# Layer norms applied on ScalarE, their scale and bias made on GpSimd, in a two-block decoder

## What was changed

`ln_halves` (DVE) is the statistics and, besides, the sum of the two half means times -0.5. `ln_scales` (POOL) takes the power and multiplies by that, which gives the bias. `ln_finish` (ACT) applies the norm, one activation with scale and bias for each sequence. In the first and last norm DVE also takes over the residual sum from POOL. In the linear projection the work on gamma and beta moves one step later; in the expert MLP the last steps of the second norm do, the tile O gets a second buffer, and the order of POOL's and DVE's parts is another. ACT's code is written out without a loop in these stages.

```diff
 
+def paired(step):
+    return lambda i, q, on: step(2 * i + q, q, on)
+
...
-def ln_stats(dve, m, s, g, p, n, src, eps):
+def ln_stats(dve, m, s, g, p, n, src, eps, halves=False):
...
+    if halves:
+        dve.tensor_tensor(m.sm[:, p, 0:n], m.sm[:, p, 0:n], m.c("minus_half")[:, 0:n], ALU.mult)
...
+def ln_halves(dve, m, s, g, p, n, src, eps):
+    dve.wait_ge(*s.nmean(g - 1))
+    ln_stats(dve, m, s, g, p, n, src, eps, halves=True)
+
+
+def ln_scales(pool, m, s, g, p, n):
+    rstd_on(pool, m, s, g, p, n)
+    pool.wait_ge(*s.rstd(g + 1))
+    pool.tensor_tensor(m.nm[:, p, 0:n], m.sm[:, p, 0:n], m.rv[:, p, 0:n], ALU.mult).then_inc(s.nmean.sem, 1)
+
+
+def ln_finish(act, m, s, g, p, n, src, dst):
+    act.wait_ge(*s.nmean(g + 1))
+    for j in range(n):
+        last = act.activation(dst(j), src(j), ACT.Identity, bias=m.nm[:, p, j:j + 1], scale=m.rv[:, p, j:j + 1])
     return last
...
-            def step(k, p, on):
-                if on[0] and add is not None:
-                    pool.wait_ge(*s.xn_ready(k - 1))
-                    pool.tensor_tensor(m.XN2[:, p], m.X[:, dyn(k * G, G), :], add[:, dyn(k * G, G), :],
-                                       ALU.add).then_inc(s.summed.sem, 1)
-                if on[1]:
-                    rstd_on(pool, m, s, k - 1, 1 - p, G)
-            pipeline(pool, NG, 2, step)
+            def step(g, p, on):
+                pool.wait_ge(*s.xn_ready(g - 1))
+                ln_scales(pool, m, s, g, p, G)
+            pipeline(pool, NG, 1, step)
 
-            def step(k, p, on):
-                if on[0]:
-                    if add is not None:
-                        dve.wait_ge(*s.summed(k + 1))
-                    ln_stats(dve, m, s, k, p, G, tiles(k, p)[1], 1e-5)
-                if on[1]:
-                    x, src = tiles(k - 1, 1 - p)
-                    ln_apply(dve, m, s, k - 1, 1 - p, G, src, x).then_inc(s.xn_ready.sem, 1)
-            pipeline(dve, NG, 2, step)
-
-        if keep_to is not None:
-            @block.scalar
-            def _(act):
-                def step(g, p, on):
+            def step(g, p, on):
+                if add is not None:
+                    dve.wait_ge(*s.xn_ready(g - 1))
+                    dve.tensor_tensor(m.XN2[:, p], m.X[:, dyn(g * G, G), :], add[:, dyn(g * G, G), :],
+                                      ALU.add).then_inc(s.summed.sem, 1)
+                    dve.wait_ge(*s.summed(g + 1))
+                ln_halves(dve, m, s, g, p, G, (lambda j: x(g, j)) if add is None else (lambda j: m.XN2[:, p, j, :]), 1e-5)
+        @block.scalar
+        def _(act):
+            def step(g, p, on):
+                ln_finish(act, m, s, g, p, G, (lambda j: x(g, j)) if add is None else (lambda j: m.XN2[:, p, j, :]),
+                          lambda j: x(g, j)).then_inc(s.xn_ready.sem, 1)
+                if keep_to is not None:
                     act.wait_ge(*s.xn_ready(g + 1))
                     act.activation(keep_to[:, dyn(g * G, G), :], m.X[:, dyn(g * G, G), :], ACT.Copy)
-                pipeline(act, NG, 1, step)
+            written_out(NG, 1, 2, paired(step))
...
         @block.gpsimd
         def _(pool):
             def step(k, p, on):
-                g, q = k - 1, 1 - p
-                if on[1]:
-                    rstd_on(pool, m.second, s.second, g, q, 3 * G)
-                if on[0]:
-                    rstd_on(pool, m, s, k, p, G)
-                if on[1]:
+                if on[0]:
+                    pool.wait_ge(*s.xn_ready(k - 1))
+                    ln_scales(pool, m, s, k, p, G)
+                if on[2]:
+                    pool.wait_ge(*s.norm2(k - 1))
                     for i in range(3):
-                        u = f.U[:, q, i * G:(i + 1) * G]
-                        pool.wait_ge(*s.norm2(g + 1))
+                        u = f.U[:, p, i * G:(i + 1) * G]
                         pool.tensor_tensor(u, u, bcast(m.w("y_gamma"), 1, G), ALU.mult).then_inc(s.scaled.sem, 1)
-            pipeline(pool, NG, 2, step)
+                if on[1]:
+                    ln_scales(pool, m.second, s.second, k - 1, 1 - p, 3 * G)
+            pipeline(pool, NG, 3, step)
...
         def _(act):
             def step(k, p, on):
-                act.wait_ge(*s.x_turned(k + 1))
-                act.wait_ge(*s.q_done(k - 1))
-                act.activation(f.XT[:, p, :], m.ps[p][:, :], ACT.Copy).then_inc(s.xt_ready.sem, 1)
-                act.activation(m.X[:, dyn(k * G, G), :], f.XN[:, p], ACT.Copy).then_inc(s.x_kept.sem, 1)
-            pipeline(act, NG, 1, step)
+                if on[0]:
+                    act.wait_ge(*s.x_turned(k - 1))
+                    ln_finish(act, m, s, k, p, G, lambda j: m.X[:, dyn(k * G + j, 1), :].rearrange("p a d -> p (a d)"),
+                              lambda j: f.XN[:, p, j, :]).then_inc(s.xn_ready.sem, 1)
+                    act.wait_ge(*s.xn_ready(k + 1))
+                    act.activation(m.X[:, dyn(k * G, G), :], f.XN[:, p], ACT.Copy)
+                    act.wait_ge(*s.x_turned(k + 1))
+                    act.wait_ge(*s.q_done(k - 1))
+                    act.activation(f.XT[:, p, :], m.ps[p][:, :], ACT.Copy).then_inc(s.xt_ready.sem, 1)
+                if on[1]:
+                    g, q = k - 1, 1 - p
+                    act.wait_ge(*s.based(g - 1))
+                    qkv = lambda j: m.ps[2 + 2 * (j // G) + q][:, (j % G) * D:(j % G + 1) * D]
+                    ln_finish(act, m.second, s.second, g, q, 3 * G, qkv,
+                              lambda j: f.U[:, q, j, :]).then_inc(s.norm2.sem, 1)
+            written_out(NG, 2, 2, paired(step))
...
+                if on[0]:
+                    ln_halves(dve, m, s, k, p, G, x, 1e-5)
+                if on[3]:
+                    for i in range(3):
+                        dve.wait_ge(*s.scaled(3 * (k - 3) + i + 1))
+                        last = dve.tensor_tensor(
+                            places[i][:, dyn((k - 3) * G * S, G * S)].rearrange("p (b d) -> p b d", b=G),
+                            f.U[:, q, i * G:(i + 1) * G], bcast(m.w("y_beta"), 1, G), ALU.add)
+                    last.then_inc(s.based.sem, 1)
                 if on[1]:
                     dve.wait_ge(*s.q_done(g + 1))
-                    ln_stats(dve, m.second, s.second, g, q, 3 * G, qkv, 1e-6)
-                if on[0]:
-                    ln_stats(dve, m, s, k, p, G, x, 1e-5)
-                if on[2]:
-                    for i in range(3):
-                        dve.wait_ge(*s.scaled(3 * (k - 2) + i + 1))
-                        last = dve.tensor_tensor(
-                            places[i][:, dyn((k - 2) * G * S, G * S)].rearrange("p (b d) -> p b d", b=G),
-                            f.U[:, p, i * G:(i + 1) * G], bcast(m.w("y_beta"), 1, G), ALU.add)
-                    last.then_inc(s.based.sem, 1)
-                if on[0]:
-                    dve.wait_ge(*s.x_turned(k - 1))
-                    dve.wait_ge(*s.x_kept(k - 1))
-                    ln_apply(dve, m, s, k, p, G, x, lambda j: f.XN[:, p, j, :]).then_inc(s.xn_ready.sem, 1)
-                if on[1]:
-                    dve.wait_ge(*s.based(g - 1))
-                    ln_apply(dve, m.second, s.second, g, q, 3 * G, qkv,
-                             lambda j: f.U[:, q, j, :]).then_inc(s.norm2.sem, 1)
-            pipeline(dve, NG, 3, step)
+                    ln_halves(dve, m.second, s.second, g, q, 3 * G, qkv, 1e-6)
...
     (f.YB, f.U, f.XT, f.R, f.O, f.ON, f.OW, f.NB
-     ) = carve(m.ring, [(2, G, D), (2, G, D), (2, G * S), (2, G, D), (G, D), (G, D), (G, D), (D,)])
+     ) = carve(m.ring, [(2, G, D), (2, G, D), (2, G * S), (2, G, D), (2, G, D), (G, D), (G, D), (D,)])
...
         def _(pool):
             def step(k, p, on):
                 g, q = k - 1, 1 - p
+                if on[0]:
+                    pool.wait_ge(*s.xn_ready(k - 1))
+                    pool.tensor_tensor(f.YB[:, p], m.Y[:, dyn(k * G, G), :], bcast(w("ob"), 1, G),
+                                       ALU.add).then_inc(s.summed.sem, 1)
                 if on[4]:
                     pool.wait_ge(*s.norm2(k - 3))
                     pool.wait_ge(*s.fin_based(k - 4))
                     pool.tensor_tensor(f.OW[:, :, :], f.ON[:, :, :], bcast(w("n2w"), 1, G),
                                        ALU.mult).then_inc(s.fin_scaled.sem, 1)
-                if on[1]:
-                    rstd_on(pool, m, s, g, q, G)
-                if on[0]:
-                    pool.wait_ge(*s.xn_ready(k - 1))
-                    pool.tensor_tensor(f.YB[:, p], m.Y[:, dyn(k * G, G), :], bcast(w("ob"), 1, G),
-                                       ALU.add).then_inc(s.summed.sem, 1)
                 if on[3]:
-                    rstd_on(pool, m.second, s.second, k - 3, q, G)
+                    ln_scales(pool, m.second, s.second, k - 3, q, G)
                 if on[1]:
                     pool.wait_ge(*s.xn_ready(g + 1))
                     pool.wait_ge(*s.res_added(g - 1))
@@ -1911,6 +1931,8 @@
```

(113 more changed lines are left out.)

## The program it belongs to

```python
def _layernorm(x, axis=-1, eps=1e-05):
    m = jnp.mean(x, axis=axis, keepdims=True)
    v = jnp.var(x, axis=axis, keepdims=True)
    return (x - m) / jnp.sqrt(v + eps)
...
x = _layernorm(x + L0_attn(x))
x = _layernorm(x + L0_xattn(x, ctx))
x = _layernorm(x + L0_ffn(x))       # two layers of local attention and gated MLP
x = _layernorm(x + L1_attn(x))
x = _layernorm(x + L1_xattn(x, ctx, ctx))   # linear attention
x = _layernorm(x + L1_ffn(x))       # four experts, gated
```

```python
qh = _split_heads(_layernorm(q @ wq, ln_gamma, ln_beta))
kh = _split_heads(_layernorm(k @ wk, ln_gamma, ln_beta))
vh = _split_heads(_layernorm(v @ wv, ln_gamma, ln_beta))
...
x = _layernorm(x + o, n1w, n1b)
ff = jax.nn.relu(x @ l1w.T + l1b) @ l2w.T + l2b
return _layernorm(x + ff, n2w, n2b)
```

## Where the time went without the edit

| | |
|---|---|
| time, median of 3 runs | 3287.7 us (3286.33 to 3290.79) |
| the profiled execution | 3290.89 us, its span 3288.8 us |
| PE, PEld busy | 2606.6 us (79%), 1788.8 us (54%) |
| DVE, ACT, POOL busy | 2206.9 us (67%), 1560.7 us (47%), 1827.6 us (56%) |
| linear projection, 1805 to 1925 us: PE, DVE, ACT, POOL busy, PE clock | 45.88, 103.25, 8.47, 63.53 us of 120, 0.59 |
| a stretch of an expert MLP, 3205 to 3252 us: the same | 31.80, 38.91, 10.57, 23.07 us of 47, 0.83 |
| last norm, 3251 to 3288.8 us: the same | 0, 21.83, 0, 17.96 us of 37.8 |
| one relu eviction 128x512 on ACT in the expert MLP | 687 ns |
| scaling by gamma on POOL, 128x512, in the linear projection | 1286 ns, three for each group |

### Profiler output for the unedited kernel

The page is one execution under the profiler, slowest core; times in us unless marked ns, Lnnn a source line. Parts: engine busy times, 40 slices in busy tenths (PEclk is TensorE's granted clock), DMA queues, the critical chain, the costliest instruction groups (busy, mean ns, idle before and its releaser), DMA issues. The chain is left out here.

```text
span 3288.8 us, 72407 instructions
## 1 busy us (share of the span) xinstructions
PE 2606.6 (79%) x22340; PEld 1788.8 (54%) x22340; DVE 2206.9 (67%) x5592; ACT 1560.7 (47%) x3062; POOL 1827.6 (56%) x2159
## 2 busy tenths in 40 slices
PE   5889968988778988877997443798789779878973
PEld 3555635666546666434775332465556546555652
DVE  2774656767557666556776977586757757684877
ACT  2664546676336676214664000375247327624741
POOL 2764636666236664148885532475457537654754
PEclk9999989999989999989999667899899889989986
DMA  3222200000000000000000000120022012101200
GB/s 127 88 67 67 77 22 0 0 0 0 1 1 0 0 0 0 0 15 1 0 0 14 13 0 15 40 91 31 15 79 83 1 35 95 48 0 61 97 6 26
DMA packets 98573, 100.21 MB, mean 30 GB/s; under 512 B 10144, under 2 KB 94432, under 8 KB 97760
## 3 DMA queue, kind: packets, MB, share of 16 engines
q1 hardware_dynamic: 98400, 98.04, 9.1%
HBM read 17.06 MB, written 2.10 MB: 6 GB/s over the span
## 5 line engine op out<-in xcount | busy, mean ns | idle before, releaser
L515 DVE TENSOR_REDUCE small<-banks 128x8 f32<-128x1024 f32 x384 | 465.9, 1219 | 193.3 <-PE banks L395 190.4
L366 POOL CAST blocks<-stack 32x512 fp32r<-32x512 f32 x768 | 474.0, 617 | 90.0 <-PE banks L411 33.9
L474 ACT ACTIVATE ring<-banks 128x1024 f32<-128x1024 f32 x384 | 393.4, 1024 | 183.0 <-PE banks L411 175.6
L827 POOL TENSOR_TENSOR small<-small,C 128x4 f32<-128x4 f32 (+1 forms) x144 | 175.2, 1219 | 397.3 <-DVE small L809 397.3
L411 PE MATMUL banks<-blocks,stack 128*128 128x512 f32 x768 | 307.5, 478 | 22.5 <-ACT ring L474 11.3
L1140 ACT ACTIVATE arena<-banks,arena 128x128 f32<-128x128 f32 x512 | 191.9, 456 | 148.6 <-DVE arena L1216 147.1
L454 PE MATMUL banks<-ring 128*32 128x128 f32 x6144 | 210.6, 278 | 3.1 <-ACT ring L488 1.2
L1031 PE MATMUL banks<-W,arena 128*128 128x512 f32 x384 | 209.0, 628 | 2.6 <-ACT arena L1183 2.6
L1195 DVE TENSOR_TENSOR arena<-banks,arena 128x512 f32<-128x512 f32 x128 | 87.9, 687 | 182.2 <-ACT arena L1133 182.2
L347 POOL TENSOR_TENSOR arena<-arena,ring 128x256 f32<-128x256 f32 x192 | 140.3, 738 | 115.8 <-PE banks L411 58.8
L454 PEld LDWEIGHTS banks<-ring 128*32 128x32 f32 x6144 | 158.9, 111 | 74.0 <-issue 42.6
(11 more groups left out here) (263 smaller groups left out, 6808.1 us busy)
## 6 DMA issues: line engine op xcount, KB each, us to landing
stack<-ring SPq DMA_DIRECT2D x384, 128.0 KB, 2.1
stack<-arena SPq DMA_DIRECT2D x192, 128.0 KB, 2.1
W<-experts SPq DMA_DIRECT2D x4, 1220.0 KB, 5.4
W<-weights SPq DMA_DIRECT2D x1, 4422.0 KB, 15.7
ring<-ctx_t SPq DMA_DIRECT2D x16, 256.0 KB, 2.8
blocks<-small SPq DMA_DIRECT2D x192, 16.0 KB
out<-X SPq DMA_DIRECT2D x8, 256.0 KB, 2.3
C<-consts SPq DMA_DIRECT2D x1, 643.0 KB, 4.5
```

Of the source, the lines that this page charges most:

```text
L366: pool.tensor_copy(m.QB[rows, t.par, :, j, :], m.Qd[rows, t.slot, :, t.half].bitcast(F32)).then_inc(s.blocked.sem, 1)
L474: act.activation(m.PTS[:, (2 * t.at + u) % 3], m.banks[:, 4:6, :], ACT.Exp, scale=scale).then_inc(s.exped.sem, 1)
L515: dve.tensor_reduce(m.mxs[:, t.par, 2 * u:2 * u + 2, :], m.banks[:, 2 * u:2 * u + 2, :].rearrange("p j (r s) -> p j r s", r=NU), AXX, ALU. ...
L827: pool.tensor_tensor(m.rv[:, p, 0:n], m.ve[:, p, 0:n], m.c("minus_half")[:, 0:n], ALU.pow).then_inc(s.rstd.sem, 1)
```

## Forecast, written ahead of the run

The prediction took DVE to bound the linear projection and first norm, POOL's sum the last norm, and PE's wait for ACT the expert MLPs: -30 - 10 - 9 + 5 = -44 us, so 3244, stated as 3248 us (3222 to 3285).

## Timing with the edit

New time over old: 1.0114, so slower.

| | before | after |
|---|---|---|
| time, median of 4 runs (lowest to highest) | 3287.01 us (3283.05 to 3290.79) | 3325.39 us (3317.46 to 3329.80) |
| ratio | | 1.0114, 95% interval 1.0092 to 1.0137 |
| span of the profiled execution | 3288.8 us | 3315.7 us (its time, 3317.46, is the lowest of the four) |
| DVE, ACT busy | 2206.9, 1560.7 us | 2020.0, 1733.6 us |
| the four expert MLPs, together | 407.1 us | 465.4 us |

The kernel became 1.1% slower. DVE lost 187 us of work and ACT got 173 more, as the change wants it, and PE's clock over the whole run is the same (0.913 and 0.914). The rows of the stages run from the first to the last instruction of a stage on any engine, by the timelines: three kinds of changed stages gain 15.8 + 2.7 + 9.0 = 27.5 us, and the expert MLPs lose 58.3.

The account below looks back on a forecast made before the run.

Parts of the forecast that it names:

- forecast to lose 5: Four expert MLPs: 5 us lost together, for PE's wait on ACT and the longer pipeline.
- the price of one application: ACT's applications of a norm: 0.20 us apart by its small operations, 0.9 us for each norm of a group.
- a wait of 2.7 us in each group: Expert MLPs: PE's transposes wait for ACT about 2.7 us a group with handovers, against 2.6 us before.
- the path: Expert MLPs: PE waits for ACT's last relu (about 0.75 us), the old group's second norm, then the new one's first.
- opposite case: Expert MLPs: applications 0.3 us or more, PE waits 3.5 us and more, clock halves oftener; near 3310 us; slower given 0.08.
- a ring: Linear projection: POOL's gamma, power with product, and ACT's twelve applications set the pace, about 9.5 us a group.
- 30 predicted: Linear projection: 4 us less in each of eight groups, 30 us saved.
- 10 predicted: Last norm: eight groups save 10 us or a little more, from 4.54 us a group through POOL's sum.
- 2.7 predicted for the part that limits: Last norm: sum and statistics both on DVE, about 2.7 us a group.
- 9 predicted: First norm: limited by DVE at about 3.2 us a group, goes to 2 and saves 9 us.

Follow-up runs that it names:

- the four variants: Changed kernel with, in the expert MLP: old code put back (3269.57 us); norms' order turned (3274.68 us); plain copies (3258.66 us); first norm before the relus (3271.10 us).

## Looking back

### Why the prediction was wrong

The prediction said 3248 us, 1.2% faster; measured was 1.1% slower, 3325 us, with 58 us lost in the four expert MLPs and 28 us gained in the other changed stages. The expert MLPs had been forecast to lose 5.

**The main cause.** In a full step of an expert MLP, PE's transposes wait until ACT has done the last relu, four applications of an older group's second norm and four of the new group's first norm. That wait is 3.85 us, of which 3.17 us are the eight applications. Before, DVE had let PE wait 0 to 4.5 us in the steps behind the first. The waits sum to 124.4 us over the four MLPs in place of 81.9, which is 42.5 of the 58 us; the second layer's matmuls, slower by the clock, are 9.2 more, and a longer end of each MLP about 10. (Smaller items go the other way, 3 us among them for the second layer's own waits.) With the expert MLP alone put back, the whole kernel took 26 us less than before. With the order of the two norms on ScalarE turned and nothing else changed, the wait falls to 2.31 us and the kernel gets 58 us faster than the change, 0.65% below the kernel before.

**The step that failed: the price of one application.** The prediction took two small operations that start 0.20 us apart as the pace, so 0.9 us for four and a wait of 2.7 us in each group. They were copies without operands. An application with a scale and a bias for each partition takes 481 ns and starts 0.39 us after the one before, 1.65 us for four. As a plain copy without the two operands it took 297 ns, 0.20 us apart, and the kernel 74 us less than the change. The transposes' waits then summed to 85.9 us, 4 more than before, so the path was foreseen rightly (the relu, then eight applications), and the price of one of them was the term that was mis-sized. The kernel before had the price in its own rows: on tiles of 128x512 an activation without such operands (a plain copy), one with a bias, and one with bias and scale. The last of the four rows is an exponential of the local attention, which runs 512 times on tiles of 128x128, the size in question, with both operands:

```profile
L1597 ACT ACTIVATE ring<-banks 128x512 f32<-128x512 f32 x8 | 4.8, 597 | 101.2 <-PE banks L1588 101.2
L1953 ACT ACTIVATE arena<-banks,W 128x512 f32<-128x512 f32 x128 | 87.9, 687 | 157.1 <-PE banks L1935 156.6
L1958 ACT ACTIVATE ring<-banks,W 128x512 f32<-128x512 f32 x32 | 24.8, 776 | 92.2 <-PE banks L1941 92.2
L1140 ACT ACTIVATE arena<-banks,arena 128x128 f32<-128x128 f32 x512 | 191.9, 456 | 148.6 <-DVE arena L1216 147.1
```

That is 90 ns for each operand; on the 301 ns of the 128x128 copy it makes 0.48 us, and the exponential's 456 ns come within 6% of it without any sum. The Trainium skill, page "ScalarE: Activation LUTs", section "What ACT_TABLE_LOAD costs", states the same: each per-partition operand adds about 93 ns, and activations one behind the other overlap by about 93 ns. The traces agree in the expert MLP (90 ns; 481 ns long and about 385 apart). In the linear projection, where the same applications read from the banks, they overlap more: 480 ns long and about 345 apart.

**The clock was left out of the sum.** The prediction had it only in its opposite case, though the waits of the kernel before already cost clock. With the change the 32 matmuls of the second layer take 5.1 to 5.8 us behind 16 of the 20 waits of 3.85 us, because the granted clock is at its lower level of 1.2 GHz for a part of them, and 3.74 us at 2.4 GHz behind the other four. With the order of the norms turned, they take 3.74 to 3.83 us behind 23 of 28 waits of 2.31 us. Over the four experts that is 151.7 us against 126.6, so nearly half of what the turned order gave back (25 of 58 us) is clock. Against the kernel before it is less, 9.2 us, for that kernel also paid: in its third expert the matmuls behind waits of 2.04, 4.08 and 3.15 us took 5.2, 5.5 and 6.0 us, and over the four experts they took 142.5. That wait of 2.04 us, and the four of 3.85 us with 3.74 us behind them, show that the length of one wait does not settle whether the clock falls; what else does was not tried.

**The expert MLP's end.** A smaller part: from the last matmul of the third expert to the end of its MLP it took 8.2 us before and 10.8 after, since POOL's power for the last group is asked for later (the weighted sum of the group before now stands ahead of the statistics on DVE) and the applications take 1.65 in place of 1.12 us. Four times 2.6 us makes 10 us. This is read from the traces alone and was not tried apart.

**The linear projection.** The prediction had a ring set the pace there: ACT's twelve applications, gamma on POOL, and POOL's power and product. That was right; the limit moved from DVE to this ring. It takes 11.68 us a group and not 9.5, since the twelve applications take 4.29 us (2.5 predicted) and gamma 4.25 (3.75). From 13.7 us the saving is 2 us for each of eight groups: 15.8 us in the trace of the change and 13 to 14 in those of the four variants, 30 predicted.

**The norms.** The last norm gained 9.0 us (10 predicted), with 2.9 us a group on average (2.7 predicted for the part that limits). The first norm gained 2.7 us (9 predicted): I had taken 3.2 us a group before and 2 after, without looking at that stage, and it took 2.8 and 2.2.

**The opposite case** named just this: 0.3 us or more for an application, waits over 3.5 us, the clock at half in more groups, near 3310 us. Its mechanism was right; by rows of the kernel before, which priced the operands, it deserved far more than the chance of 0.08.

### What to carry to other kernels

Price an operation that moves to another engine from a row of that engine with the same size and the same kind of operands, not from its shortest row; here such a row stood in the kernel before, 512 times. An engine with idle time is not free for work ahead of a hand-over: its queue puts the moved work into the wait of whoever stands behind it, so put what the next engine needs first and the old group's work after it; that order alone was worth 58 us here, twice what all the other stages gained. And where a wait of the matmul engine grows, look at how long the matmuls behind it take at either clock before summing only the wait.

### What was not expected of the hardware

Per-partition operands of ScalarE's activations cost about 90 ns each at both sizes seen: 597, 687 and 776 ns on 128x512 with none, one and two, and 297 against 481 ns on 128x128 with none and two. (Activations on 128x512 without such operands range from 592 to 653 ns by what they compute, read and write.) And a wait of TensorE costs more than its length: where it waited 2.31 us in every step its clock stayed at 2.4 GHz over the matmuls behind in 23 of 28 steps (126.6 us for 1024 of them), and where it waited 3.85 us it fell in 16 of 20 (151.7 us), so that 1.5 us more of waiting cost 3.3 us in a step where it fell. Yet a single wait of 2.04 us in the kernel before also had a fallen clock behind it (5.18 us for 32 matmuls), and four waits of 3.85 us had none.
